# Payload and places of the routed groups kept twice, their scatters dealt over four batches, and two elementwise steps moved from GpSimd to VectorE

## What was changed

`pay` and `idx` get two copies, chosen by the parity of the group, and the last group's own ones fall away. There is one semaphore for each group and chunk in place of running counts, so the group loops of ScalarE, VectorE and TensorE, loops of the device before, are written out. The 16 scatter steps of a group are dealt over its four batches, 4 a batch. LN1's low part and the bias add are computed by VectorE.

```diff
-        pay = sb("pay", [P, GT, ROW], U32)
-
-        pay_last = Vw[:].bitcast(U32).rearrange("p (t w) -> p t w", t=GT)
+        pay = sb("pay", [P, 2, GT, ROW], U32)
...
-        idx = sb("idx", [P, 2, GT], U32)
-        idx_last = sb("idx_last", [P, 2, GT], U32)
+        idx = sb("idx", [P, 2, 2, GT], U32)
...
         def payload(g):
-            last = isinstance(g, int) and g == NG - 1
-            return (pay_last, idx_last[:]) if last else (pay[:], idx[:])
+            return pay[:, g % 2], idx[:, g % 2]
+
+        def moved(g, q):
+            return s(f"moved{g}_{q}")
...  GpSimd
-            def ln1_lo(b, q):
-                pool.wait_ge(s("xn_hi"), b + 1)
-                nc.gpsimd.tensor_tensor(Xh[:, q, 1], xn[:, q], Xh[:, q, 0], ALU.subtract).then_inc(s("xn_split"), 1)
...
-            def bias_add(b):
-                pool.wait_ge(s("xn_ready"), b + 1)
...
-            def body(g, tail, moves):
-                if moves:
+            for g in range(NG):
+                if g > 1:
                     route(g - 2)
                 for j in range(GB):
                     b = g * GB + j
-                    ln1_lo(b + 1, (j + 1) % 2)
+                    if g > 0 and j == 2:
+                        ln2_rstd(g - 1, 2)
+                        ln2_rstd(g - 1, 3)
+                    if g > 1:
+                        group_moves(g - 2, 4 * j, 4 * j + (4 if j == 2 else 2))
                     ln1_rstd(b + 2, j % 2)
-                    if moves and j < 2:
-                        for m in moves16[5 * j:5 * j + 3]:
-                            scatters(g - 2, *m)
-                    bias_add(b)
-                    if moves and j < 2:
-                        for m in moves16[5 * j + 3:5 * j + 5]:
-                            scatters(g - 2, *m)
-                    if tail and j == 1:
-                        ln2_rstds(g - 1, moves)
+                    if g > 1 and j != 2:
+                        group_moves(g - 2, 4 * j + 2, 4 * j + 4)
+                    if g > 0 and j == 1:
+                        ln2_rstd(g - 1, 0)
+                        ln2_rstd(g - 1, 1)
...  ScalarE
-            def ln2_hi(g, q, moved):
+            def ln2_hi(g, q):
                 act.wait_ge(s("xn2_ready"), NC * g + q + 1)
-                if moved:
-                    act.wait_ge(s(f"moved{q}"), MOVED * g)
+                if g >= 2:
+                    act.wait_ge(moved(g - 2, q), MOVED)
...
-            with act.Fori(2, NG) as g:
-                body(g, True, True)
+            for g in range(NG):
+                body(g, g > 0)
...  VectorE, in a batch
                     v_lo(b, q, 0)
+                    if b > 1:
+                        bias_add(b)
                     if not stats_last:
                         ln1_stats(b + 2, q)
+                        ln1_lo(b + 1, 1 - q)
...
                     if stats_last:
                         v_lo(b, q, 1)
                         z_lo(b - 1, j - 1, range(NC))
+                        ln1_lo(b + 1, 1 - q)
                         ln1_stats(b + 2, q)
...
-            with dve.Fori(1, NG) as g:
+            for g in range(1, NG):
                 body(g, True)
...  TensorE
-            with pe.Fori(1, NG) as g:
+            for g in range(1, NG):
                 body(g, True)
```

More of the change, by code:

```diff
@@ L177, in gnn_moe_kernel @@
         XT = sb("XT", [P, 2, 2, N], F16)
-        Vw = sb("Vw", [P, GT * ROW], F32)
-        V = Vw[:, 0:4 * N].bitcast(F16).rearrange("p (q h r n) -> p q h r n", q=2, h=2, r=2)
+        Vw = sb("Vw", [P, 4 * N], F32)
+        V = Vw[:].bitcast(F16).rearrange("p (q h r n) -> p q h r n", q=2, h=2, r=2)
         Z2 = sb("Z2", [P, 2, NC, GB, D], F16)
@@ L376, in _ @@
             sp.wait_ge(s("table"), 1)
+            for q in range(NC):
+                sp.wait_ge(moved(0, q), MOVED)
+                sp.wait_ge(moved(1, q), MOVED)
             load_tiles(0, STARTS[1])
@@ L385, in _ @@
             for q in range(NC):
-                sp.wait_ge(s(f"moved{q}"), MOVED * (NG - 1))
+                sp.wait_ge(moved(NG - 2, q), MOVED)
             load_tiles(STARTS[1], STARTS[2])
@@ L389, in _ @@
             for q in range(NC):
-                sp.wait_ge(s(f"last{q}"), MOVED)
+                sp.wait_ge(moved(NG - 1, q), MOVED)
             sp.wait_ge(s("pad_st"), 16 + 16 * E)
@@ L432, in ln1_rstd @@
                 nc.gpsimd.tensor_tensor(shift[:, q], negm[:, q], rstd[:, q], ALU.mult).then_inc(s("rstd"), 1)
-            def ln1_lo(b, q):
-                pool.wait_ge(s("xn_hi"), b + 1)
-                nc.gpsimd.tensor_tensor(Xh[:, q, 1], xn[:, q], Xh[:, q, 0], ALU.subtract).then_inc(s("xn_split"), 1)
             def route(g):
                 pool.wait_ge(s("route"), g + 2)
-            def moved(g, q):
-                return s(f"last{q}") if g == NG - 1 else s(f"moved{q}")
             def scatter(g, k, tiles):
@@ L454, in second_rows @@
                 at = payload(g)[0][:, q * GB:(q + 1) * GB, D]
-                pool.wait_ge(moved(g, q), (0 if g == NG - 1 else MOVED * g) + MOVED // 2)
+                pool.wait_ge(moved(g, q), MOVED // 2)
                 nc.gpsimd.tensor_tensor(at, at, one[:], ALU.add).then_inc(s("second_rows"), 1)
@@ L472, in ln2_rstd, with group_moves @@
                 nc.gpsimd.tensor_tensor(shift2[:, q], negm2[:, q], rstd2[:, q], ALU.mult).then_inc(s("rstd2"), 1)
-            def bias_add(b):
-                pool.wait_ge(s("xn_ready"), b + 1)
[L476 to L479, removed]
+            def group_moves(g, first, end):
+                for m in moves16[first:end]:
+                    scatters(g, *m)
             ln1_rstd(0, 0)
-            ln1_lo(0, 0)
             ln1_rstd(1, 1)
-            def body(g, tail, moves):
-                if moves:
+            for g in range(NG):
+                if g > 1:
                     route(g - 2)
@@ L490, in body @@
                     b = g * GB + j
-                    ln1_lo(b + 1, (j + 1) % 2)
-                    ln1_rstd(b + 2, j % 2)
-                    if moves and j < 2:
-                        for m in moves16[5 * j:5 * j + 3]:
-                            scatters(g - 2, *m)
-                    bias_add(b)
-                    if moves and j < 2:
-                        for m in moves16[5 * j + 3:5 * j + 5]:
-                            scatters(g - 2, *m)
-                    if tail and j == 1:
-                        ln2_rstds(g - 1, moves)
[L503 to L513, removed]
-                body(g, True, True)
+                    if g > 0 and j == 2:
[3 more added lines that the diff above has]
+                        group_moves(g - 2, 4 * j, 4 * j + (4 if j == 2 else 2))
+                    ln1_rstd(b + 2, j % 2)
+                    if g > 1 and j != 2:
[3 more added lines that the diff above has]
+                        ln2_rstd(g - 1, 1)
             route(NG - 2)
-            for m in moves16[:8]:
-                scatters(NG - 2, *m)
+            group_moves(NG - 2, 0, 8)
             for q in range(NC):
                 ln2_rstd(NG - 1, q)
-                for m in moves16[8:][q * 2:q * 2 + 2]:
-                    scatters(NG - 2, *m)
+                group_moves(NG - 2, 8 + 2 * q, 10 + 2 * q)
             def put_tile(t):
@@ L639, in weights, with body @@
                     ins.then_inc(s("f_hi"), 1)
-            def body(g, tail, moved):
+            def body(g, tail):
                 for j in range(GB):
@@ L648, in body @@
                         v_hi(b, j % 2, 0)
-                        ln2_hi(g - 1, 2, moved)
+                        ln2_hi(g - 1, 2)
                         v_hi(b, j % 2, 1)
@@ L680, in body @@
                         ln2_norm(g - 1, 0)
-                        ln2_hi(g - 1, 0, moved)
+                        ln2_hi(g - 1, 0)
                         ln2_norm(g - 1, 1)
-                        ln2_hi(g - 1, 1, moved)
+                        ln2_hi(g - 1, 1)
                     if tail and j == 2:
@@ L686, in body @@
                         rt_evac(g - 1, 1)
-                        ln2_hi(g - 1, 3, moved)
+                        ln2_hi(g - 1, 3)
                     if not tail and j in (1, 2):
@@ L690, in body @@
                 z_hi(g * GB + 3, 3, range(NC))
-            body(0, False, False)
-            body(1, True, False)
-            with act.Fori(2, NG) as g:
-                body(g, True, True)
+            for g in range(NG):
+                body(g, g > 0)
             u_hi(NG - 1)
@@ L706, in _ @@
             ln2_norm(NG - 1, 0)
-            ln2_hi(NG - 1, 0, False)
+            ln2_hi(NG - 1, 0)
             act.wait_ge(s("table"), 1)
@@ L710, in _ @@
             ln2_norm(NG - 1, 1)
-            ln2_hi(NG - 1, 1, False)
+            ln2_hi(NG - 1, 1)
             def between(t):
@@ L716, in between @@
                     ln2_norm(NG - 1, t + 2)
-                    ln2_hi(NG - 1, t + 2, False)
+                    ln2_hi(NG - 1, t + 2)
                 if t == 2:
```

(12 more changed lines are left out.)

## The computation

```python
x = x + gnn(layernorm(x), adj, ...)     # 8 Euler steps over the 512 nodes
#   h = x0 @ fc_w.T + fc_b ; step: h += (1/8) * (sig(alpha)*0.5*(adj@h - h) + h@w_eff - h + x0)
x = x + ffn(layernorm(x), ...)          # top 2 of 8 experts, hidden width 341
#   probs = softmax(x @ router_w.T); the two largest, renormalised, are the gates
#   y_e = (silu(x @ w1_e.T) * (x @ w3_e.T)) @ w2_e.T ; out = sum of gate_e * y_e
```

## Baseline

| what | before |
|---|---|
| median time (3 runs) | 701.89 us (700.39 to 702.12) |
| profiled execution: its time, its span | 701.37 us, 699.6 us |
| busy: TensorE, VectorE, ScalarE, GpSimd | 575.7, 410.7, 390.1, 356.9 us |
| mean granted clock of TensorE | 0.928 |
| LN1 low part on GpSimd (line 436), x17 | 1197 ns each |
| scatter to `slots` on GpSimd (line 448), x96 without the last group's | 991 ns each |
| bias add on GpSimd (line 478), in the chain | 1.23 to 1.28 us each |
| 384-column matmuls of lines 1269 to 1271, start to start, 223.50 to 225.13 us | 0.16 us |
| the same, 238.18 to 243.80 us | 0.32 us |
| places of groups 0, 2 written by VectorE (line 1030), start | 183.6, 357.8 us |

### Profiler output for the unedited kernel

One profiled execution on the slowest core, in us unless ns is written; L12 is line 12 of the kernel. 1 busy time (PEld: TensorE's weight loads), 2 busy tenths in 40 slices (PEclk: granted clock), 3 DMA queues, 4 the chain that ended last, 5 costly groups with the idle time before them and its releaser, 6 DMA issues.

```text
span 699.6 us, 16162 instructions
## 1 busy us (share of the span) xinstructions
PE 575.7 (82%) x4953; PEld 391.0 (56%) x4954; DVE 410.7 (59%) x1353; ACT 390.1 (56%) x1042; POOL 356.9 (51%) x398
## 2 busy tenths in 40 slices
PE   4998989999999399993986788995998999999400
PEld 2445544555454254542542577884887899899400
DVE  4965554565656156562585368863664666666364
ACT  3343544377343463424621798884786888898400
POOL 2211232233388633886337864777777765555400
PEclk9999999999999699997998799998999999999755
DMA  7622300000011000111004122325333333322298
GB/s 217 173 89 81 137 0 1 1 1 1 12 41 44 32 0 8 44 42 34 0 24 114 41 72 72 89 76 148 85 83 82 109 93 82 90 79 64 78 373 306
DMA packets 34181, 54.63 MB, mean 78 GB/s; under 512 B 7061, under 2 KB 24853, under 8 KB 32714
## 3 DMA queue, kind: packets, MB, share of 16 engines
q1 hardware_dynamic: 25498, 35.79, 17.4%
q0 software_dynamic: 8640, 18.30, 7.9%
HBM read 31.59 MB, written 24.58 MB: 80 GB/s over the span
## 4 chain that ended last, share of the span: by engine, by line
PE 36%; POOL 22%; DVE 15%; issue 9%; ACT 9%; DMA 7%; SPq 1%; DVEq 0%; ACTq 0%; POOLq 0%
POOL slots L448 12%; PE ps L1269 8%; PE ps L1270 8%; PE ps L1271 8%; POOL ybuf L529 6%; PE ps L1544 3%; PE ps L1545 3%; PE ps L1546 3%; POOL rstd L470 2%; ACT xn L557 1%; DMA B<-ybuf 1%; DVE stage L1228 1%; DVE Z L848 1%; DMA Z<-ybuf 1%; DMA ybuf<-xn,B 1%
## 5 line engine op out<-in xcount | busy, mean ns | idle before, releaser
L529 POOL DMA_INDIRECT ybuf<-xn,B x142 | 138.3, 974 | 72.9 <-ACT xn L747 40.9
L1228 DVE SCALAR_TENSOR_TENSOR stage<-ps,stage 128x256 f32<-128x256 f32 x213 | 85.9, 424 | 83.7 <-ACT stage L731 82.0
L1544 PE MATMUL ps<-XT,W 128*128 128x256 f16 x426 | 119.1, 280 | 10.5 <-DVE stage L1228 7.1
L1545 PE MATMUL ps<-XT,W 128*128 128x256 f16 x426 | 118.7, 279 | 0.0
L1546 PE MATMUL ps<-XT,W 128*128 128x256 f16 x426 | 118.6, 278 | 0.0
L448 POOL DMA_INDIRECT slots<-pay,idx x96 | 95.1, 991 | 42.3 <-issue 23.5
L731 ACT ACTIVATE stage<-ps 128x256 f32<-128x256 f32 x213 | 78.6, 391 | 22.0 <-PE ps L1546 20.0
L1269 PE MATMUL ps<-W,B 128*128 x426 | 77.8, 221 | 2.2 <-ACT xn L747 1.1
L547 ACT ACTIVATE B<-stage 128x256 f16<-128x256 f32 (+1 forms) x214 | 75.2, 416 | 5.8 <-DVE stage L1228 5.7
L1270 PE MATMUL ps<-W,B 128*128 x426 | 77.4, 221 | 0.0
L1233 DVE TENSOR_TENSOR B<-stage,B 128x256 f16<-128x256 f32 x213 | 77.3, 419 | 0.0
(11 more groups left out here) (230 smaller groups left out, 1377.9 us busy)
## 6 DMA issues: line engine op xcount, KB each, us to landing
B<-slots SPq DMA_DIRECT2D x71, 137.0 KB, 2.3
Z<-ybuf SPq DMA_DIRECT2D x4, 1024.0 KB, 8.5
out_rows<-X SPq DMA_DIRECT2D x8, 512.0 KB, 5.8
stage<-in_w_t SPq DMA_DIRECT2D x2, 1364.0 KB
ybuf<-xn,B POOLq DMA_INDIRECT x142
U<-ybuf SPq DMA_DIRECT2D x2, 1024.0 KB, 8.3
B<-ybuf SPq DMA_DIRECT2D x2, 1024.0 KB, 10.0
slots<-pay,idx POOLq DMA_INDIRECT x96, 2.4
```

Source lines behind the costliest of these rows:

```text
L529: nc.gpsimd.indirect_dma_start(out=ybuf, out_offset=bass.IndirectOffsetOnAxis(ap=XS[:, u, a, D:D + 1], axis=0), in_=Y[:, u % NY, a, :], in ...
L1228: v.scalar_tensor_tensor(hf[:, q, c], ps[:, c, SLOT:2 * SLOT], p2(-SW), sil[:, q, c], ALU.mult, ALU.mult).then_inc(s(f"h_whole{c}"), 1)
L1544: mm(o, hi, XTf[:, q, 0], start=True, stop=False)
L1545: mm(o, hi, XTf[:, q, 1], start=False, stop=False)
```

## A guess before measuring

TensorE was taken to bound the adjacency groups, apart from one long wait each in groups 2 and 3. 701.9 us, less 29 gained, plus 4 of costs, gave about 677 us, 8 times in 10 between 669 and 688.

## Measured

Run time went down by 3.6%.

The change takes the median from 702.0 us to 676.27 us (four executions each; 674.72 to 677.76 us after). The ratio is 0.9638, with a 95% interval of 0.9612 to 0.9664. The profiled execution took 677.22 us with a span of 675.4 us, and its mean granted clock was 0.947, against 0.928.

What follows compares the result with a forecast made beforehand.

Steps and rivals of the forecast that it cites:

- The holes close: Groups 2 and 3: TensorE's 11.6 us wait for the last split of Z vanishes in each, 23 us together.
- matmuls that ran at half clock: Behind each wait, about 18 matmuls run 0.32 us apart instead of 0.16; another 3 us a group comes back.
- group without gaps: Group 1, without scatters, shows TensorE bounding the adjacency groups: 84.51 us busy of 87.
- What made the hole: Old scatters land 2.40 us after issue; only then ScalarE overwrites the payload, VectorE splits, and TensorE resumes at 238.18 us.
- an addition: GpSimd's rstd2 for the third and fourth chunks also comes before that batch's scatters; no separate size given.
- VectorE's added work: Two 128x512 operations a batch on VectorE, about 0.68 us each, 22 us in all, mostly in idle time.
- in the start: At the kernel's start, where VectorE leads the chain, its added operations cost 2 us.
- new small waits: TensorE waits on the fuller VectorE, costing 1 to 2 us more.
- Everything behind group 2 would move forward as a whole: Routing of group 2 and the expert tiles keep their order and should simply start earlier; no size given.
- The path to slower: Transposes waiting for VectorE's low part, plus loop instruction loading: 2.5 us in 16 batches, about 713 us; slower's chance 0.05.

## Looking back

### Why the prediction was right in its time, and where one of its steps was not

The prediction was 677 us, in a range of 669 to 688 us, and the kernel took 676.27 us.

**The holes close: right.** The prediction took one wait of TensorE of 11.6 us in each of the groups 2 and 3 as what the change would take away (the trace has 11.6 and 11.5 us), and added 3 us a group of matmuls that ran at half clock behind them, 29 us at most. Measured between the moments at which the groups' places are written, the two groups gained 27.3 us (87.7 and 86.5 us became 73.5 and 73.4 us). TensorE's waits in them fell from 28.8 us to 6.2 us, and the mean granted clock went from 0.92 and 0.94 to 1.00. TensorE's busy time for the same matmuls fell by 4.6 us, where 6 us had been charged to the clock. The prediction's example of a group without gaps, 84.51 us busy of 87, reached some 16 us into group 2; up to 188 us it is 72.51 us of 75, so the reading holds.

**What made the hole: the step that failed.** The prediction followed the chain through the first hole to the landing of the last old scatter, after which alone ScalarE may overwrite the payload, and put the gain first of all on ScalarE no longer waiting for it; that rstd2 comes ahead of the scatters it named as an addition. The chain names the wait that ended last. It doesn't say what the time would be without it. ScalarE had waited 3.86 us for GpSimd's `shift2` of the third chunk before it waited 1.73 us for the landing, and taking the landing away leaves the first. With the second copies alone, in GpSimd's old order, the kernel took 697.18 us, 5 us less than before, and TensorE still waited up to 10.0 us. The forecast time came out all the same, because the change closes the holes by both ways at once and the sum charged for the whole hole; the agreement is no proof of the path that the prediction gave.

**The main cause is GpSimd's order of work.** GpSimd works its steps off as they are written. In the kernel before, 26 of a group's 32 scatters, about 1.26 us each from start to start, stood ahead of the small steps that give ScalarE the third chunk's factors, and TensorE stood behind ScalarE. The change deals the scatters over four batches, so that only 16 stand ahead of those steps, and none between the steps of one chunk and the next. In the first hole the steps of the first chunk start at 218.98 us before and 213.99 us after, those of the third at 229.87 us and 219.16 us: of the 10.7 us by which the third come earlier, 5.0 us are there at the first; the rest goes with the six scatters that stood between the first and the third. The two parts of the order were not run apart. With everything of the change kept and only this order put back, the kernel took 699.86 us: 23.6 us of the 25.7 us are lost. The second copy is what makes the order possible. With one copy and the small steps first the kernel took 709.08 us, since the old rows, now sent later, held up the payload for 11.33 us. The second copies bring 5 us without the order, and the small steps first lose 7 us without the copies, so the gains of the two may not be added.

**VectorE's added work: its length was right, its price was put high.** The two operations were forecast at 0.68 us each and 22 us in all; they take 0.68 us each and 22.4 us in all. VectorE's busy time rose by only 9.9 us, since other operations of VectorE became shorter (below). The prediction charged 2 us in the start. The writing of group 0's places, the first of these moments, moved from 183.6 to 184.5 us, but a kernel with both steps on VectorE and GpSimd's old order had it at 183.6 us, and the kernel with nothing but its loops written out at 183.0 us, so the price lies between nothing and 1 us. It charged 1 to 2 us for new small waits, and TensorE's waits for the low part in groups 2 and 3 are 1.5 us.

On GpSimd the two operations took 1.20 and 1.27 us. The Trainium skill, in "GPSIMD Engine Reference", section "Elementwise — side-by-side cycle accounting", gives 4497 ns against 2293 ns for an addition of two float32 tensors of 2048 elements a partition, a ratio of 1.96. Here, at 512 elements, the bias addition took 1270 ns against 681 ns, a ratio of 1.86, and the low part 1197 ns against 683 ns, a ratio of 1.75, so the trace agrees in direction and nearly in size.

Yet the move is not where most of the time came from: a kernel that left both steps on GpSimd, with the new order and four scatters ahead of the low part in the third batch, took 678.93 us, 2.7 us more than the change. With the low part ahead of all eight scatters of that batch the kernel took 688.58 us, so the move also makes the order easier to get right.

**Everything behind group 2 would move forward as a whole: nearly.** From the places of group 3 to the end both kernels took 266.3 us. The stretch before that, with the scatters of group 2 and the first expert tiles, took 2.2 us more than before (77.7 against 75.5 us). TensorE waits longer there for ScalarE's transposed rows (11.7 against 10.5 us), and its mean clock is 0.89 against 0.91. The kernel with nothing but its loops written out also takes 77.7 us there, so neither the copies nor the order nor the move is needed for it; that kernel then takes 264.9 us to the end. Why the stretch varies stays open.

**The path to slower: it did not come.** 2.5 us a batch for transposes that wait for the low part on VectorE were named. All of those waits in the kernel come to 4.0 us, 1.5 us of them in groups 2 and 3. The written-out loops, those of three engines and not of four (GpSimd's was written out before), alone changed nothing that can be measured (700.93 us; ratio 1.0009, interval 0.9983 to 1.0034).

**The clock.** Behind the holes the 384-column matmuls started 0.32 us apart and elsewhere 0.16 us, at granted clocks of one half and full (1.2 and 2.4 GHz). In the windows of 20 us around the first hole the clock rose from 0.66 to 1.00 once TensorE had no idle stretch there. The Trainium skill, in "TensorE: Matmul & The Clock Gate", section "Back-to-back issue gap", has N / 1.2 ns at the low level and N / 2.4 + 2.5 ns at the high one for the gap of a matmul by itself, which is 320 and 162.5 ns for 384 columns. The trace agrees, though its matmuls run in a stream.

### What to carry to other kernels

The chain of waits names the last condition to come true; look in the waiting engine's own timeline for the one just before it, since taking only the last away may gain little more than its own length (here waits of 1.73 and 1.62 us, and 5 us in all). On an engine that issues indirect DMAs (1.26 us each here) put the small steps that another engine waits for ahead of them, and don't put a step that itself waits ahead of work that is ready. A second buffer can be worth little by its missing wait and much by the order that it permits, as here, so test it together with that order.

### What the runs showed of the hardware

VectorE's subtraction for the payload (128x512, both inputs in SBUF) took 888 ns on average in groups 0 to 2 before and 697 ns over all groups after:

```profile
L947 DVE TENSOR_TENSOR pay<-xn,pay 128x512 f16<-128x512 f32 x12 | 10.7, 888 | 33.0 <-ACT pay L547 33.0
```

```profile
L932 DVE TENSOR_TENSOR pay<-xn,pay 128x512 f16<-128x512 f32 x16 | 11.1, 697 | 23.6 <-ACT pay L522 23.6
```

The mean hides two kinds. Nine of the twelve took about 0.69 us, and three, one a group, took 1.46 to 1.49 us. During each of the three GpSimd was at the bias addition, as here:

```profile
248.17 1.27 POOL L478 TENSOR_TENSOR X<-X,biasf 128x512 f32<-128x512 f32 x1
```

```profile
248.50 1.49 DVE L947 TENSOR_TENSOR pay<-xn,pay 128x512 f16<-128x512 f32 x1 [1.68 <-ACT pay L547]
```

Each made TensorE wait 0.9 us. With GpSimd's old order, the longest was 1.38 us with the two elementwise steps on GpSimd and 0.72 us with them on VectorE, though GpSimd issued its scatters in the same order in both. So it is GpSimd's elementwise steps that stretch it and not its scatters. The Trainium skill, in "SBUF — State Buffer", section "Who interferes with whom", says that a VectorE instruction with two SBUF inputs contends with a GpSimd instruction that reads SBUF; the trace agrees.

A second operation of VectorE also became shorter: the 34 small steps that write `negm` went from 308 to 171 ns on average, 4.7 us in all. Their median is 170 ns in both kernels, but the longest took 1241 ns before and 219 ns after. With GpSimd's old order the mean was 275 ns with the two elementwise steps on GpSimd and 178 ns without; with the new order it was 175 ns even with them there. What stretches these few was not tried further.
